# Two paired-head attentions: the maximum taken over both heads at once, key products in two banks, values one block a slot

## The diff under test

The two heads of a score step go into two neighbouring banks, one wait stands ahead of both products, one signal follows them, and VectorE takes the maximum of both heads in one instruction (four score banks as two pairs, in place of three single ones). The key products get two banks in place of three, so that each head has its own. The values come in at most one block a slot, but for one slot of the first attention that has two, where runs of two or three blocks stood in every other slot. ScalarE copies the finished partial sums one slot later.

```diff
-    VALUE_RUNS = {15: [(0, 2), (2, 4), (4, 6), (6, 8), (8, 11), (11, 13), (13, 15)],
-                  13: [(0, 2), (2, 4), (4, 6), (6, 7), (7, 9), (9, 11), (11, 13)]}
+    VALUE_RUNS = {15: [(), (0, 1), (1, 2), (2, 3), (3, 5), (5, 6), (6, 7), (7, 8),
+                       (8, 9), (9, 10), (10, 11), (11, 12), (12, 13), (13, 14), (14, 15), ()],
+                  13: [(), (0, 1), (1, 2), (2, 3), (3, 4), (4, 5), (5, 6),
+                       (6, 7), (7, 8), (8, 9), (9, 10), (10, 11), (11, 12), (12, 13)]}
...
-        self.score_bank = [k.psS[:, n, :] for n in range(3)]
-        self.key_bank = [k.psS[:, 3, :], k.psT[:, 0, :], k.psT[:, 1, :]]
+        self.score_bank = [k.psS[:, 2 * n:2 * n + 2, :] for n in range(2)]
+        self.key_bank = [k.psT[:, 0, :], k.psT[:, 1, :]]
...
+        m = g * self.steps + n
+        if m >= 2:
+            pe.wait_ge(*self.peak_done(m - 1))
         for h in range(2):
-            m = 2 * (g * self.steps + n) + h
-            if m >= 3:
-                pe.wait_ge(*self.peak_done(m - 2))
             rows = self.score_rows(h)
-            self.k.nc.tensor.matmul(self.score_bank[m % 3][:, 0:w], self.queries(rows, g, h, s * P, P), self.keys(rows, g, h, c0, w),
-                                    start=True, stop=True).then_inc(self.score_ready.sem, 1)
+            last = self.k.nc.tensor.matmul(self.score_bank[m % 2][:, h, 0:w], self.queries(rows, g, h, s * P, P), self.keys(rows, g, h, c0, w),
+                                           start=True, stop=True)
+        last.then_inc(self.score_ready.sem, 1)
...
             for h in range(2):
-                if n == 0 and m + h >= 3:
-                    pe.wait_ge(*self.exp_done(m + h - 2))
+                if n == 0 and m + h >= 2:
+                    pe.wait_ge(*self.exp_done(m + h - 1))
                 rows = self.key_rows(h)
-                last = self.k.nc.tensor.matmul(self.key_bank[(m + h) % 3][0:w, n * S:(n + 1) * S], self.keys(rows, g, h, col, w),
+                last = self.k.nc.tensor.matmul(self.key_bank[(m + h) % 2][0:w, n * S:(n + 1) * S], self.keys(rows, g, h, col, w),
                                                self.queries(rows, g, h, 0, S), start=True, stop=True)
...
-                if 0 <= q - 1 < self.quads and i % 2 == 0 and 4 * odd + i // 2 < len(runs):
-                    for blk in range(*runs[4 * odd + i // 2]):
+                if 0 <= q - 1 < self.quads:
+                    for blk in range(*runs[self.NB * odd + i] or (0,)):
                         self.pe_values(pe, q - 1, blk)
...
-                if i == self.NB - 2 and odd and 0 <= q - 1 < self.quads:
+                if i == self.NB - 1 and odd and 0 <= q - 1 < self.quads:
                     self.act_partial(act, q - 1)
...
-        for h in range(2):
-            m = 2 * (g * self.steps + n) + h
-            dve.wait_ge(*self.score_ready(m + 1))
-            self.k.nc.vector.tensor_reduce(self.peak[:, 2 * h + s, c:c + 1], self.score_bank[m % 3][:, 0:w], AX_X, ALU.max).then_inc(self.peak_done.sem, 1)
+        m = g * self.steps + n
+        dve.wait_ge(*self.score_ready(m + 1))
+        self.k.nc.vector.tensor_reduce(self.peak[:, s:s + 3:2, c], self.score_bank[m % 2][:, :, 0:w], AX_X, ALU.max).then_inc(self.peak_done.sem, 1)
```

More of the change, by code:

```diff
@@ L511, in finish @@
         for sig in (self.score_ready, self.peak_done):
-            sig.passed(2 * self.steps * pairs)
+            sig.passed(self.steps * pairs)
         self.split_step.passed(3 * pairs)
@@ L811, in act_exp @@
             act.wait_ge(*self.turned(m + 1))
-            bank, probs = self.key_bank[m % 3], self.probT[0:w, g % self.RING, h]
+            bank, probs = self.key_bank[m % 2], self.probT[0:w, g % self.RING, h]
             self.k.nc.scalar.activation(probs[:, blks[0]:blks[-1] + 1, :].rearrange("p b q -> p (b q)"), bank[0:w, 0:len(blks) * S],
@@ L841, in dve_maximum @@
             dve.wait_ge(*self.shift_made(g))
-        for h in range(2):
-            m = 2 * (g * self.steps + n) + h
-            dve.wait_ge(*self.score_ready(m + 1))
-            self.k.nc.vector.tensor_reduce(self.peak[:, 2 * h + s, c:c + 1], self.score_bank[m % 3][:, 0:w], AX_X, ALU.max).then_inc(self.peak_done.sem, 1)
+        m = g * self.steps + n
+        dve.wait_ge(*self.score_ready(m + 1))
+        self.k.nc.vector.tensor_reduce(self.peak[:, s:s + 3:2, c], self.score_bank[m % 2][:, :, 0:w], AX_X, ALU.max).then_inc(self.peak_done.sem, 1)
     def dve_shift(self, dve, g):
-        dve.wait_ge(*self.peak_done(2 * self.steps * (g + 1)))
+        dve.wait_ge(*self.peak_done(self.steps * (g + 1)))
         if g >= 2:
```

## The computation

```python
def _L0_xattn_ref(x, context, w_qkv, w_proj, b_proj):
    NUM_HEADS = 16
    ...
    k = jnp.concatenate([extra_k, k], axis=2)
    v = jnp.concatenate([extra_v, v], axis=2)
    dtype = q.dtype
    attn = jnp.einsum('bhnd,bhmd->bhnm', q * scale, k).astype(jnp.float32)
    attn = jax.nn.softmax(attn, axis=-1).astype(dtype)
    out = jnp.einsum('bhnm,bhmd->bhnd', attn, v)
    out = out.transpose(0, 2, 1, 3).reshape(B, N, C)
    return out @ w_proj.T + b_proj

def _L1_xattn_ref(memory, query, seq_mask, b):
    NUM_HEADS = 8
    ...
    logits = jnp.einsum('bhqd,bhkd->bhqk', Q, K) + b[0]
    mask = seq_mask.astype(jnp.float32)[:, None, None, :]
    logits = logits + -1e+30 * (1.0 - mask)
    weights = jax.nn.softmax(logits, axis=-1)
    out = jnp.einsum('bhqk,bhkd->bhqd', weights, V)
```

## Baseline

| | |
|---|---|
| time before, median of 3 runs | 4323.07 us (4322.1 to 4331.86) |
| the profiled execution's own time | 4330.21 us |
| its span in the profile | 4328.2 us |
| mean granted TensorE clock | 0.928 |
| busy over the span: PE, VectorE (DVE), ScalarE (ACT) | 86%, 67%, 53% |
| key exponentials of the first attention (ACT) | 368.1 us for 682 in two of the banks |
| maxima of the first attention (DVE) | 586.5 us for 1024 |
| maxima of the second attention (DVE) | 259.2 us for 512 |

### Profiler output for the unedited kernel

How to read it: one execution, slowest core, us unless ns; L and a number is a source line. 1 busy time by engine, 2 the same in 40 slices (tenths; PEclk the granted TensorE clock), 3 DMA queues, 4 the chain that set the end, 5 groups by cost and what they waited for, 6 DMA issues and landing times. The chain is left out here.

```text
span 4328.2 us, 72316 instructions
## 1 busy us (share of the span) xinstructions
PE 3714.1 (86%) x28012; PEld 2232.8 (52%) x28017; DVE 2900.0 (67%) x4526; ACT 2286.6 (53%) x3860; POOL 1621.7 (37%) x1655
## 2 busy tenths in 40 slices
PE   2599999899549997699779999999999999999654
PEld 2133333378414443566446666666666666666442
DVE  3588888734347763655337777777777777777757
ACT  3388888833226664122226566565666565666330
POOL 2011111100031110421007776667766667676410
PEclk7699999989769997799789999999999999999877
DMA  5322222100055430100010000000000000000010
GB/s 176 75 48 53 48 46 48 23 23 18 22 77 83 77 45 2 30 2 2 9 61 1 16 1 16 1 16 1 16 1 16 1 16 1 1 1 1 7 30 24
DMA packets 117717, 122.89 MB, mean 28 GB/s; under 512 B 19008, under 2 KB 95648, under 8 KB 116992
## 3 DMA queue, kind: packets, MB, share of 16 engines
q1 hardware_dynamic: 115800, 117.25, 12.6%
q10 hardware_dynamic: 1584, 1.12, 0.2%
HBM read 102.51 MB, written 15.68 MB: 27 GB/s over the span
## 5 line engine op out<-in xcount | busy, mean ns | idle before, releaser
L845 DVE TENSOR_REDUCE att_peak.1<-psS 128x1 f32<-128x512 f32 (+1 forms) x1024 | 586.5, 634 | 90.5 <-PE psS L718 81.1
L2181 POOL TENSOR_TENSOR key_sums_0.1<-key_sums_0.1,prob_0.1 128x512 f32<-128x512 f32 x256 | 440.4, 1720 | 29.0 <-POOL key_sums_0.1 L2181 0.4
L2181 POOL TENSOR_TENSOR key_sums_1.1<-key_sums_1.1,prob_1.1 128x512 f32<-128x512 f32 x256 | 421.1, 1645 | 28.7 <-POOL key_sums_1.1 L2181 0.4
L813 ACT ACTIVATE att_probT.1<-psT 128x512 f32<-128x512 f32 (+1 forms) x682 | 368.1, 568 | 72.6 <-PE psT L747 35.6
L718 PE MATMUL psS<-key_stack.1,query_stack.1 64*128 64x512 bf16 (+1 forms) x1024 | 307.9, 379 | 79.1 <-DVE att_peak.1 L845 48.2
L845 DVE TENSOR_REDUCE att_peak.2<-psS 128x1 f32<-128x512 f32 (+1 forms) x512 | 259.2, 567 | 157.9 <-PE psS L718 156.4
L2090 DVE TENSOR_TENSOR att_highest.1<-att_highest.1,prob_0.1 128x1024 f32<-128x1024 f32 (+1 forms) x160 | 273.8, 1711 | 128.2 <-ACT prob_0.1 L2025 121.6
L2090 DVE TENSOR_TENSOR att_highest.1<-att_highest.1,prob_1.1 128x1024 f32<-128x1024 f32 (+1 forms) x160 | 279.8, 1749 | 114.3 <-ACT prob_1.1 L2025 107.6
L2111 DVE TENSOR_TENSOR prob_0.1<-prob_0.1,psO 128x1024 f32<-128x1024 f32 (+1 forms) x256 | 243.9, 1015 | 49.0 <-PE psO L1941 49.0
L2111 DVE TENSOR_TENSOR prob_1.1<-prob_1.1,psO 128x1024 f32<-128x1024 f32 (+1 forms) x256 | 243.9, 1015 | 49.0 <-PE psO L1941 49.0
L2176 POOL TENSOR_TENSOR key_sums_0.1<-prob_0.1 128x512 f32<-128x512 f32 x64 | 92.0, 1438 | 455.9 <-ACT prob_0.1 L2031 455.9
(11 more groups left out here) (690 smaller groups left out, 8221.7 us busy)
## 6 DMA issues: line engine op xcount, KB each, us to landing
key_stack.1<-key_parts SPq DMA_DIRECT2D x384, 58.0 KB
key_stack.2<-key_parts SPq DMA_DIRECT2D x96, 200.1 KB
ctx_rows.1<-in_ctx_dram SPq DMA_DIRECT2D x8, 1536.0 KB
key_parts<-split_parts.1 SPq DMA_DIRECT2D x8, 1200.8 KB, 5.7
ctx_keys_0.1<-in_ctx_dram SPq DMA_DIRECT2D x4, 768.0 KB
ctx_keys_1.1<-in_ctx_dram SPq DMA_DIRECT2D x4, 768.0 KB
ctx_values_0.1<-in_ctx_dram SPq DMA_DIRECT2D x4, 768.0 KB
ctx_values_1.1<-in_ctx_dram SPq DMA_DIRECT2D x4, 768.0 KB
```

The lines of the kernel that those rows point to most:

```text
L813: self.k.nc.scalar.activation(probs[:, blks[0]:blks[-1] + 1, :].rearrange("p b q -> p (b q)"), bank[0:w, 0:len(blks) * S], ACT.Exp).then_i ...
L845: self.k.nc.vector.tensor_reduce(self.peak[:, 2 * h + s, c:c + 1], self.score_bank[m % 3][:, 0:w], AX_X, ALU.max).then_inc(self.peak_done. ...
L2181: nc.gpsimd.tensor_tensor(acc, acc, own[:, h, c * BANK:(c + 1) * BANK], ALU.add).then_inc(self.summed.sem, 1)
```

## Expected

The prediction took ScalarE's busy time plus bare waits for key products as the bound: +98 us in the first attention and +13 in the second, in sum +55 to +111, likeliest near +100. Forecast 4423 us, range 4365 to 4480.

## Timing with the edit

Slower: a run takes 2.5% more time than it did.

| | before | after |
|---|---|---|
| time, median (range) | 4322.59 us (4315.92 to 4331.86) | 4429.51 us (4428.64 to 4440.45) |
| ratio | | 1.0252, 95% interval 1.0227 to 1.0277 |
| span in the profile | 4328.2 us | 4426.9 us |
| first attention, first maximum to last value product | 170.3 to 877.0, 706.7 us | 170.8 to 969.2, 798.4 us |
| second attention, the same | 1243.4 to 1632.0, 388.6 us | 1335.4 to 1735.8, 400.4 us |

The kernel became 2.5% slower. The first attention lost 91.7 us and the second 11.8 us; the rest of the program came out 4.8 us shorter in these two profiles (their spans differ by 98.7 us, the two attentions by 103.5).

The account below looks back on a forecast made before the run.

Parts of the forecast that it names:

- this gap: Small-head attentions: ScalarE idle 0.54 us between exponentials, formerly beside head 1's exponential, now bare in six slots a pair.
- 12.2 us a pair: First attention: ScalarE's 8.95 us busy plus 3.24 of gaps, against 10.66 before; +98 us over 64 pairs.
- 11.8 in the second: Second attention: 7.80 busy plus 3.24 of gaps gives 11.0, plus 0.8 for its first slot; 11.41 before, +13 us.
- a gap of 0.4 us: First attention: possible shorter gap where both heads' products run side by side; takes 54 us off the +98.
- 3.24: Both attentions: us a pair of bare ScalarE idle time, from a 0.54 us gap in six slots.
- the 0.8 us more for the slot with two score steps: Second attention: estimated extra us a pair because its first slot holds two score steps, raising 11.0 to 11.8.
- the order of the products: Key products: head 1's first waits for both earlier exponentials; head 0's second block, issued behind it, delays head 0's exponential.
- The two relieving parts: Merged maximum halves VectorE's reductions; values in one block a slot replace 1.05 us TensorE runs; no separate gain given.
- ten in a row: VectorE's old single maxima: ten reductions take 5.97 us, 0.597 each, the basis for saying VectorE saves a little.
- The other side: Both attentions: gap hides, VectorE's and TensorE's shortened work sets 9.2 and 10.9 us a pair, 4215 us; faster 0.12.

## Review

### Why the prediction was right on the time, and where a step of it was off

**The main cause.** The kernel is slower because the small-head attentions have two banks for key products in place of three. In the kernel before with that alone changed, the time rose from 4320.24 to 4505.51 us, +185. Spreading the value blocks, alone, took the kernel before to 4241.92 us, -78, and on top of two banks it took 4505.51 to 4438.7, -67. So the two banks cost 185 us without the spread and 197 us with it. The merged maximum, put on top of those two, took 4438.7 to 4429.51, which lies within the spread of the runs (4426.77 to 4439.1 without it, 4428.64 to 4440.45 with it). The loss of 107 us is what the two banks cost less what the spread gave back.

**Where the bound goes.** The prediction said that the first product for head 1 must wait for both exponentials of the slot before, that TensorE's order puts head 0's second block behind it, and that ScalarE would then be idle six times a pair. The profile after has 385 such waits in the first attention and 192 in the second, for 64 and 32 pairs: six a pair. That held. It also said that before the change this gap lay hidden beside head 1's exponential. That held for half of it: the profile before already has 193 such waits in the first attention, 103.2 us together, and 96 in the second, 111.7 us.

**The size.** The forecast was 12.2 us a pair in the first attention, +98 us, and 11.8 in the second, +13 us. Measured were 12.1 and 11.8 us a pair, +91.7 and +11.8 us, and 4429.51 us where 4423 was forecast. In the first attention one term was too large and another was missing. The gap was taken as 0.54 us in both attentions; it is mostly 0.55 in the second, but 0.44 in most slots of the first, where the two heads' products run side by side: three of them took 0.39 us there, and 0.50 in the second attention, as this row shows. The forecast had named a gap of 0.4 us for that, but only as its lower end, which adds up to +57 and not to the +55 that it gives.

```profile
1425.58 0.50 PE L750 MATMUL psT<-query_stack.2,key_stack.2 102*128 102x256 bf16 x3 [0.21 <-ACT att_probT.2 L816]
```

The Trainium skill, page "TensorEngine Tiling (Array Packing)", section "Key Properties", says that different tiles of the array can run matmuls in parallel; the trace agrees, with those 0.39 us against 0.50. In all, the first attention's waits come to 179.9 us, or 2.81 a pair where 3.24 was forecast. On the other side, fewer exponentials follow on each other's heels, where they overlap (two in a row take 1.08 us, one alone 0.60), and ScalarE's busy time rose from 572.64 to 586.24 us, which the sum had not counted. Waits up by 179.9 - 103.2 = 76.7 us and busy time up by 13.6 make 90.3 of the 91.7 us. In the second attention the 0.8 us more for the slot with two score steps stand in no row: its gap was 0.97 us in the stretch read, 0.42 more than the usual 0.55. All waits together came to 126.0 / 32 = 3.94 us a pair, against 3.24 + 0.8 = 4.04 in the sum. That the time came so near has some luck in it: the sum holds no term for the values, and with the same two banks and the old runs of values the loss was 185 us.

**The reason, which was too narrow.** The prediction put the loss on the order of the products, head 0's second block behind head 1's first. With all of head 0's products first, the changed kernel still took 4368.47 us, and ScalarE still waited 135.7 us in the first attention. The order is worth about 60 us (61 there, 59 without the merged maximum). The larger part, 138 us over the kernel with the value spread alone, stays with the two banks in that order too. The stretch of the timeline that was read says how: TensorE is held for a bank that an exponential has only just left, values and scores of the next slot stand behind that wait, and so its key products come late again. Some 32 of the 138 us at most can be TensorE's lower clock (an estimate, worked out in the last section).

**The two relieving parts.** The prediction said that the merged maximum and the spread of the values relieve engines that share the bound, and priced neither. The spread does, by 78 us alone. The merged maximum did not, with two key banks. Two in a row take 2.36 us, one of them 1.22, so the second adds 1.14; of the old single ones two in a row take 1.28, one of them 0.68, so the second adds 0.60, and two such 1.20. A merged one in a row saves about 0.06 us:

```profile
504.94 1.22 DVE L847 TENSOR_REDUCE att_peak.1<-psS 128x2 f32<-128x1024 f32 x1
506.81 2.36 DVE L847 TENSOR_REDUCE att_peak.1<-psS 128x2 f32<-128x1024 f32 x2 [0.66 <-PE psS L720]
```

```profile
399.42 1.28 DVE L845 TENSOR_REDUCE att_peak.1<-psS 128x1 f32<-128x512 f32 x2
```

(The 0.597 us each that the prediction took from ten in a row is a mean over two sizes and two short stops: two of the ten are of 321 elements.) VectorE's busy time falls by some 19 us in the first attention, but in the changed kernel it isn't the bound, and it does not wait less for scores, as was said, but more, 197.7 us against 81.1.

**The other side.** The way to a faster kernel was said to be a gap that hides, with 9.2 and 10.9 us a pair and 4215 us; the 10.9 stand in no row. With three key banks and the values spread, ScalarE's waits fell to 18.0 + 8.8 = 26.8 us in the first attention and the time to 4241.92 us, with 9.7 and 10.7 us a pair (620.8 / 64 and 343.7 / 32) and VectorE as the bound of the first attention. In these runs the gap hides only with the third bank and the values spread, and the merged maximum, which takes four score banks, is what uses that bank up. What the merged maximum would give with three key banks, where VectorE is the bound, was not measured.

### What to carry to other kernels

In this kernel a PSUM bank (a piece of the memory into which TensorE writes its products) for which a producer and a consumer take turns was worth the work that it let the producer do ahead. TensorE runs its program in order, and where it stood at a wait for a bank it held back everything behind it, for VectorE too. Before giving a bank away, lay the consumer's end, the signal, the product and the next start on one line, and count how often a round has it bare. And time the parts of a bundled change one by one: here one part gained 78 us, one cost 185, and the one for whose sake the bank went gave nothing that could be measured beside that loss.

### What the runs showed of the hardware that was not expected

TensorE's granted clock fell after some of its stalls. Windows of 1 us in the first attention, of the changed kernel with head 0's products first (start and end, length, then the busy time of TensorE, its weight load, VectorE, ScalarE and POOL; the granted clock stands behind POOL's):

```profile
506.00:507.00 1.00, 0.01 (x1) 0.04 (x2) 1.00 (x2) 1.00 (x3) 0.00 (x0) 1.00 0.06 16
507.00:508.00 1.00, 0.98 (x8) 0.32 (x12) 0.69 (x1) 0.87 (x3) 0.00 (x0) 0.93 0.12 34
508.00:509.00 1.00, 1.00 (x10) 0.13 (x4) 0.00 (x0) 0.55 (x2) 0.00 (x0) 0.50 0.17 48
```

TensorE stands still from 506 to 507, starts again after a wait of 1.16 us, and from 508 on its granted clock is 0.50, that is 1.2 in place of 2.4 GHz, to 511; two score products that take 0.39 us elsewhere take 0.61 there. It does not follow every time: an equal wait of 1.16 us that ended at 438.38 in the same run left the clock at 1.00.

Over the first attention, from the first key exponential to the last, the mean clock was 0.98 before, 0.96 after, and 0.94 in this run; it was 0.98 with the value spread alone, and 0.94 with the value spread, two banks and head 0's products first. How much of the loss is due to that was not separated, but an estimate says how much it can be at most, as if TensorE alone set the pace all the time. The share of the clock that is missing, times the length, is 0.02 x 682.0 = 14 us before and 0.04 x 776.0 = 31 us after, so some 17 of the 91.7 us that the first attention lost. Between the value spread alone (0.02 x 620.8 = 12 us) and the same with two banks and head 0's products first (0.06 x 739.7 = 44 us) it is some 32 of the 138 us.
